# Scores of the block and gated attentions as one full product per batch, from keys laid out with zeros, with two sets in PSUM

## What was changed

The four groups' products of a batch become one of 128 rows by 128 columns. For that ScalarE lays the other operand out (`own_groups_scalar`): per batch four blocks of 32 columns, block g with the rows of group g and zeros elsewhere. A set of scores then fills two banks, 4 batches of 128 columns in each, so two sets fit in banks 0 to 3: in the softmax stages pair u uses banks 0 and 1 or 2 and 3, and TensorE makes the outputs two pairs behind the products instead of one; in the gated stage each pass has its own two banks. In l0x the products that fold the weights of a later stage move behind the attention. The values' outputs and sums read the probabilities in the new order.

```diff
-        def heads_products(pe, masked, other, u, after=None):
-            if after is not None:
-                for g in range(4):
-                    pe.matmul(ps[:, g, 0:2 * P], SELQ[32 * g:32 * g + 32, 0:P], over(after[32 * g:32 * g + 32, :], 1, 8),
-                              start=True, stop=False, skip_group_check=True)
-            for b in range(8):
-                n = 8 * u + b
-                for g in range(4):
-                    m = pe.matmul(ps[:, g, b * Q:(b + 1) * Q], masked[32 * g:32 * g + 32, n, :],
-                                  other[32 * g:32 * g + 32, n * Q:(n + 1) * Q], start=(after is None), stop=True,
-                                  skip_group_check=True)
+        def own_groups(u):
+            return (PTXB[:], PXF)[u // 2][:, u % 2 * T:(u % 2 + 1) * T]
+
+        def own_groups_scalar(act, out, src, sets=1):
+            for g in range(4):
+                m = act.activation(out.rearrange("p (b g q) -> p g b q", g=4, q=Q)[:, g], src.rearrange("p (b q) -> p b q", q=Q),
+                                   ACT.Copy, scale=cst("batch_of")[:, g:g + 1])
+            return m
+
+        def heads_products(pe, bank, masked, other, u, after=None):
+            for i in range(2):
+                if after is not None:
+                    pe.matmul(ps[:, bank + i, :], SELQ[0:Q, 0:P], over(after[0:Q, :], 1, 16), start=True, stop=False,
+                              skip_group_check=True)
+                for b in range(4):
+                    c = (4 * i + b) * P
+                    m = pe.matmul(ps[:, bank + i, b * P:(b + 1) * P], masked[:, 8 * u + 4 * i + b, :], other[:, c:c + P],
+                                  start=(after is None), stop=True, skip_group_check=True)
             return m
...
-        def heads_tensor(pe, name, keys, vtile):
-            for u in range(PAIRS + 1):
+        def heads_tensor(pe, name, vtile):
+            for u in range(PAIRS + 2):
                 if u < PAIRS:
                     pe.wait_ge(sem(name + "_masked"), since(name + "_masked", 2 * u + 2))
-                    if u >= 1:
-                        pe.wait_ge(sem(name + "_s_read"), since(name + "_s_read", u))
-                    heads_products(pe, MASKED, keys, u, CAUSB).then_inc(sem(name + "_scores"), 1)
+                    pe.wait_ge(sem(name + "_ot"), since(name + "_ot", u + 1))
+                    if u >= 2:
+                        pe.wait_ge(sem(name + "_s_read"), since(name + "_s_read", u - 1))
+                    heads_products(pe, 2 * (u % 2), MASKED, own_groups(u), u, CAUSB).then_inc(sem(name + "_scores"), 1)
                     if u + 1 < PAIRS:
                         vtile(u + 1)
-                if u >= 1:
-                    n = u - 1
+                if u >= 2:
+                    n = u - 2
...
@@ l0a_tensor
                     pe.wait_ge(sem("l0a_masked"), since("l0a_masked", 2 * u + 2))
+                    pe.wait_ge(sem("l0a_ot"), since("l0a_ot", OWN_FIRST[u]))
                     if u >= 1:
-                        pe.wait_ge(sem("l0b_pt"), since("l0b_pt", u))
-                    heads_products(pe, MASKED, A0, u).then_inc(sem("l0a_scores"), 1)
+                        pe.wait_ge(sem("l0a_pt"), since("l0a_pt", u))
+                    heads_products(pe, 0, MASKED, first_own(u), u).then_inc(sem("l0a_scores"), 1)
...
                     pe.wait_ge(sem("l0b_masked"), since("l0b_masked", 2 * u + 2))
-                    pe.wait_ge(sem("l0a_pt"), since("l0a_pt", u + 1))
-                    if u == 0:
-                        pe.wait_ge(sem("l0a_q2"), since("l0a_q2", 1))
-                    heads_products(pe, MASKEDB, A4, u).then_inc(sem("l0b_scores"), 1)
+                    pe.wait_ge(sem("l0a_ot"), since("l0a_ot", OWN_SECOND[u]))
+                    if u >= 1:
+                        pe.wait_ge(sem("l0b_pt"), since("l0b_pt", u))
+                    heads_products(pe, 2, MASKEDB, second_own(u), u).then_inc(sem("l0b_scores"), 1)
...
@@ l3a_scalar
-            heads_scalar(act, "l3a", lambda u: None)
+
+            def own(u):
+                act.wait_ge(sem("l3a_kn"), since("l3a_kn", u // 2 + 1))
+                own_groups_scalar(act, own_groups(u), A4[:, 2 * u * P:(2 * u + 2) * P]).then_inc(sem("l3a_ot"), 1)
+
+            own(0)
+            own(1)
+            heads_scalar(act, "l3a", lambda u: own(u + 1) if u < PAIRS - 1 else None)
```

More of the change, by code:

```diff
@@ L147 @@
     "q_copied": [(n, 2) for n in ("l0x_qc", "l1f_qc", "l2a_qc", "l2f_xl", "l3a_qc")],
-    "k_copied": [(n, 3 if n == "l2f_xp" else 2) for n in ("l0x_kc", "l2a_kc", "l2f_xp", "l3a_kc")],
+    "k_copied": [(n, 3 if n == "l2f_xp" else 2) for n in ("l2a_kc", "l2f_xp", "l3a_kc")],
     "out_projected": [(n, 5 if n.endswith("_ou") else 2) for n in ("l0x_out", "l0a_out", "l1x_ou", "l1a_out", "l1f_out", "l2a_out",
@@ L556, in heads_values_scalar @@
             return m
-        def heads_products(pe, masked, other, u, after=None):
-            if after is not None:
-                for g in range(4):
-                    pe.matmul(ps[:, g, 0:2 * P], SELQ[32 * g:32 * g + 32, 0:P], over(after[32 * g:32 * g + 32, :], 1, 8),
-                              start=True, stop=False, skip_group_check=True)
-            for b in range(8):
-                n = 8 * u + b
-                for g in range(4):
-                    m = pe.matmul(ps[:, g, b * Q:(b + 1) * Q], masked[32 * g:32 * g + 32, n, :],
-                                  other[32 * g:32 * g + 32, n * Q:(n + 1) * Q], start=(after is None), stop=True,
-                                  skip_group_check=True)
+        PXF = PX[:].rearrange("p r g k -> p (r g k)")
+        def own_groups(u):
[14 more added lines that the diff above has]
+                                  start=(after is None), stop=True, skip_group_check=True)
             return m
@@ L576, in heads_outputs @@
                     m = pe.matmul(ps[32 * g:32 * g + 32, bank, b * Q:(b + 1) * Q], values[:, b, 32 * g:32 * g + 32],
-                                  pt[:, (8 * g + b) * Q:(8 * g + b + 1) * Q], start=True, stop=True)
+                                  pt[:, (4 * b + g) * Q:(4 * b + g + 1) * Q], start=True, stop=True)
             return m
@@ L581, in heads_sums @@
             for g in range(4):
-                m = pe.matmul(ps[32 * g:32 * g + 32, bank, 2 * P:4 * P], cst("own_head")[:, 0:32], pt[:, g * 2 * P:(g + 1) * 2 * P],
+                m = pe.matmul(ps[32 * g:32 * g + 32, bank, 2 * P:4 * P], cst("own_head")[:, 0:32],
+                              pt.rearrange("p (b g q) -> p g b q", g=4, q=Q)[:, g],
                               start=True, stop=True)
@@ L616, in heads_vector @@
                 if u < PAIRS:
-                    s4 = ps[:, 0:4, 0:2 * P].rearrange("p g (b k) -> p g b k", k=Q)
-                    sm = SMH[:, u % 2].rearrange("p (g b k) -> p g b k", g=4, k=Q)
-                    mx = ST[:, 0, 0:32].rearrange("p (g b) -> p g b", g=4)
+                    bank = 2 * (u % 2)
+                    s4 = ps[:, bank:bank + 2, :].rearrange("p i (c k) -> p i c k", k=Q)
+                    sm = SMH[:, u % 2].rearrange("p (i c k) -> p i c k", i=2, k=Q)
+                    mx = ST[:, 0, 32 * (u % 2):32 * (u % 2) + 32].rearrange("p (i c) -> p i c", i=2)
                     dve.wait_ge(sem(name + "_scores"), since(name + "_scores", u + 1))
@@ L643, in vtile @@
                 if u == 1:
+                    pe.wait_ge(sem("l0x_ot"), since("l0x_ot", 4))
                     pe.wait_ge(sem("l0x_qc"), since("l0x_qc", 2))
@@ L653, in l0x_tensor @@
             ln_tensor(pe, 0)
-            project(pe, w("L0_xattn_Wq"), XN, (6, 7), "l0x_q", [("xn_ready", 1), ("l0x_kc", 1)])
+            project(pe, w("L0_xattn_Wq"), XN, (2, 3), "l0x_q", [("xn_ready", 1)])
+            pe.wait_ge(sem("bias_causal"), since("bias_causal", 1))
+            heads_tensor(pe, "l0x", vtile)
+            pe.wait_ge(sem("l0x_vs"), since("l0x_vs", 3))
             pe.wait_ge(sem("ld_w1"), since("ld_w1", 16))
@@ L659, in l0x_tensor @@
             for i, (c, bias) in enumerate((("q", "L1_xattn_bq"), ("k", "L1_xattn_bk"))):
-                pe.matmul(ps[:, 5, i * P:(i + 1) * P], w("L1_xattn_w" + c), HEADS[:, i, :], start=True, stop=True)
-                m = pe.matmul(ps[:, 5, 2 * P + i:2 * P + i + 1], HEADS[:, i, :], vec(bias), start=True, stop=True)
+                pe.matmul(ps[:, 6, i * P:(i + 1) * P], w("L1_xattn_w" + c), HEADS[:, i, :], start=True, stop=True)
+                m = pe.matmul(ps[:, 6, 2 * P + i:2 * P + i + 1], HEADS[:, i, :], vec(bias), start=True, stop=True)
             m.then_inc(sem("heads_folded"), 1)
-            pe.wait_ge(sem("bias_causal"), since("bias_causal", 1))
-            heads_tensor(pe, "l0x", A3, vtile)
             for h in HALVES:
@@ L672, in vtile, with own @@
                 heads_values_scalar(act, VBD[:, 8 * u:8 * u + 8, :], 6 + u % 2 if u else 4).then_inc(sem("l0x_vs"), 1)
+            def own(h):
+                act.wait_ge(sem("l0x_k"), since("l0x_k", h + 1))
```

(61 more changed lines are left out.)

## The computation

```python
# L0 cross attention: causal softmax over the first 32 tokens of ctx; L3 attention: the same on x, q and k normed by head
dot  = jnp.where(causal, jnp.einsum('bqhs,bkhs->bhqk', q, k) * scale, -jnp.inf)
out  = jnp.einsum('bhqk,bkhs->bqhs', jax.nn.softmax(dot, axis=-1), v)
# L0 attention: gated, linear, no softmax: scores are kept where key <= query, in two passes,
# the second of which takes the differences of the first pass's outputs as its values
```

## Where the time went without the edit

| what | before |
|---|---|
| median of three runs | 987.08 us |
| the profiled execution | 980.43 us, span 978.6 us |
| TensorE matmuls busy | 814.8 us, 83% |
| VectorE busy | 580.7 us, 59% |
| ScalarE busy | 348.8 us, 36% |
| GpSimd busy | 206.3 us, 21% |
| mean granted TensorE clock | 0.857 |
| L0 cross attention, score products to output projection | 23.4 to 62.7 us |
| gated attention, first score products to last outputs | 90.5 to 138 us |
| L3 attention, score products to output projection | 797.5 to 837.6 us |

### Profiler output for the unedited kernel

How to read it: one execution, slowest core, us unless ns; L and a number is a source line. 1 busy time by engine, 2 the same in 40 slices (tenths; PEclk the granted TensorE clock), 3 DMA queues, 4 the chain that set the end, 5 groups by cost and what they waited for, 6 DMA issues and landing times.

```text
span 978.6 us, 25924 instructions
## 1 busy us (share of the span) xinstructions
PE 814.8 (83%) x11454; PEld 494.6 (51%) x11454; DVE 580.7 (59%) x976; ACT 348.8 (36%) x565; POOL 206.3 (21%) x253
## 2 busy tenths in 40 slices
PE   5776889999899998686864279899999765899998
PEld 3645864444677665353333246576565444344443
DVE  2466338782566677638858864566767456615332
ACT  3324126542444333425232123234333421353441
POOL 2208005653124532000005000033443040000000
PEclk9567569999999998778577579999999855899999
DMA  6020020361220000500540005230000400021000
GB/s 237 3 82 3 3 68 1 125 222 44 65 66 3 3 3 6 191 2 1 173 169 5 2 1 177 75 98 2 3 2 2 174 2 1 23 88 64 22 0 22
DMA packets 22594, 54.68 MB, mean 56 GB/s; under 512 B 4145, under 2 KB 6970, under 8 KB 22226
## 3 DMA queue, kind: packets, MB, share of 16 engines
q1 hardware_dynamic: 22482, 53.02, 16.0%
HBM read 52.39 MB, written 0.62 MB: 54 GB/s over the span
## 4 chain that ended last, share of the span: by engine, by line
PE 69%; DVE 19%; DVEq 4%; ACT 3%; issue 2%; SPq 2%; DMA 1%
PE ps L1301 6%; PE ps L2458 6%; PE ps L2441 6%; PE ps L568 5%; PE ps L1333 3%; PE ps L1237 3%; PE ps L1194 3%; PE ps L1021 3%; PE ps L1000 3%; PE ps L1006 3%; PE ps L363 3%; PE ps L1198 3%; PE ps L409 2%; PE ps L317 2%; DVE PTXB L1842 1%
## 5 line engine op out<-in xcount | busy, mean ns | idle before, releaser
L1320 ACT ACTIVATE PTXB<-ps 128x1024 f32<-128x1024 f32 x64 | 65.5, 1024 | 101.1 <-PE ps L1312 51.6
L1243 DVE TENSOR_REDUCE RX<-ps 128x4 f32<-128x1028 f32 x64 | 78.6, 1228 | 24.5 <-PE ps L1237 24.1
L1301 PE MATMUL ps<-SHARED 64*128 64x256 f32 x512 | 72.6, 400 | 3.4 <-ACT PTXB L1320 3.0
L2494 ACT ACTIVATE SHARED<-ps,BIAS 128x512 f32<-128x512 f32 x72 | 49.1, 687 | 61.5 <-PE ps L2458 51.6
L1138 POOL TENSOR_TENSOR SHARED<-SCRATCH 128x512 f32<-128x512 f32 x36 | 49.7, 1399 | 85.9 <-ACT SCRATCH L1056 85.9
L1359 POOL TENSOR_TENSOR SHARED<-SCRATCH,CST 128x1024 f32<-128x1024 f32 x16 | 31.8, 1998 | 137.3 <-DVE SCRATCH L2352 110.7
L2441 PE MATMUL ps<-XN,TURNS 128*128 128x512 f32 x128 | 60.7, 603 | 0.0
L1301 PEld LDWEIGHTS ps<-SHARED 64*128 64x128 f32 x512 | 47.3, 186 | 25.7 <-issue 20.6
L2458 PE MATMUL ps<-SHARED,TURNS 128*128 128x512 f32 x128 | 59.6, 593 | 0.5 <-ACT SHARED L2494 0.5
L425 POOL TENSOR_TENSOR SHARED<-SCRATCH,CST 128x512 f32<-128x512 f32 x32 | 43.4, 1389 | 48.3 <-DVEq L2414 26.0
L375 ACT ACTIVATE SCRATCH<-SCRATCH 128x512 f32<-128x512 f32 x28 | 17.6, 629 | 91.7 <-DVE SCRATCH L385 91.7
(11 more groups left out here) (451 smaller groups left out, 1619.6 us busy)
## 6 DMA issues: line engine op xcount, KB each, us to landing
PTXB<-in_ctx SPq DMA_DIRECT2D x32, 257.0 KB, 2.7
TURNS<-in_l2f_w SPq DMA_DIRECT2D x16, 512.0 KB, 5.7
TURNS<-in_ctx SPq DMA_DIRECT2D x8, 514.0 KB, 3.7
TURNS<-in_ctx_tok SPq DMA_DIRECT2D x8, 512.0 KB, 4.7
TURNS<-in_l3f_w SPq DMA_DIRECT2D x1, 3584.0 KB, 12.5
TURNS<-in_l0f_w SPq DMA_DIRECT2D x2, 1536.0 KB, 7.9
PX<-combine_rows SPq DMA_DIRECT2D x6, 512.0 KB, 3.9
TOK<-combine_rows SPq DMA_DIRECT2D x6, 512.0 KB, 4.9
```

The costliest lines, as they stand in the source:

```text
L1243: dve.tensor_reduce(NEGMAX[:, 4 * b:4 * b + 4], ps[:, 0:4, 0:KEYS], AX.X, ALU.max, negate=True).then_inc(sem(n + "_mx"), 1)
L1301: pe.matmul(ps[:, 4 + r, c * 2 * P:(c + 1) * 2 * P], KALL[64 * r:64 * r + 64, b, c * P:(c + 1) * P], QB[64 * r:64 * r + 64, b % 16, :], st ...
L1320: act.activation(PTX[:, b % 2], ps[:, 4:6, :], ACT.Exp).then_inc(sem(n + "_ex"), 1)
L2494: act.activation(half(UNIT3[:, n % 8], h), ps[:, 2 * (n % 2) + h, :], ACT.Gelu, bias=BIAS3[:, n // 4, n % 4:n % 4 + 1]).then_inc(sem("l3f_ ...
```

## Expected

It took the softmax stages as bound by waits on VectorE and ScalarE, the gated stage by TensorE at its lower clock. Savings of 9 us in each softmax stage and 11 us gated, 29 of 987 us, gave 958 us, range 940 to 978.

## Timing with the edit

The edit saved 3.8% of the run time.

The kernel after takes 949.84 us (median of 947.46 to 952.07), against 987.93 us before (median of four, the three of above and one more): a ratio of 0.9621, with a 95% interval of 0.9583 to 0.9659, so 38 us are saved. The traced execution took 951.53 us, with a span of 949.7 us.

The account below looks back on a forecast made before the run.

Parts of the forecast that it names:

- the sum: All three attention stages: at full clock 9 us saved in each softmax stage and 11 us in the gated, together 29 us.
- the rival: Attention stages: clock stays half, 16 product sets cost 1 us more each, late spreads eat savings; 993 us (within 1%: 0.09).
- The new products at full clock: Attention stages: a pair's 16 full products take 2.4 us at full clock, 4.4 us at half, against 2.0 and 3.3 us.
- the waits between products go: Softmax stages: a second set of scores removes TensorE's waits; period about 6 us instead of 9.3, 9 us saved in each.
- The gated attention: Gated stage, TensorE nearly always busy at the lower clock: about 10.5 us to about 7.5 us a pair, 11 us over four.
- The L3 attention: Last softmax stage: at full clock a period of about 6 us instead of 9.3, so 9 us saved.
- The spreads: Attention stages: 16 added spreads by ScalarE, each about 1.55 us, mostly in its idle time.

## Afterwards

### Why the prediction was right, and where its sizes were off

The forecast was 958 us in a range of 940 to 978 us, with 29 us saved; 949.84 us were measured, 38 us saved. The direction held, and the mechanism did in the gated and the L0 cross attention. In the L3 attention the clock was not the full one that the sum took, the terms of two stages were mis-sized, and the rival's sum was wrong.

**The main cause.** Two things together: products that use all 128 rows, with which TensorE's granted clock is higher in the two attentions at the start (0.86 instead of 0.51 and 0.89 instead of 0.56), and a second set of scores, which takes VectorE's reading out of TensorE's way: ahead of the second pair's products of the L0 cross attention TensorE waited 1.73 us for VectorE in the kernel before, 1.70 us with one set, and not at all with two. With one set of scores, all else as in the kernel after, the kernel takes 982.26 us, so 32 of the 38 us are gone. With both sets but products of only 32 rows, which leave out three quarters of the heads, it takes 966.12 us, so 16 us are gone. They are worth different things in different stages. In the gated attention, which TensorE bounds (busy for 38.8 of 48.6 us before), the stretch from the first score products to the output projection is 48.6 us before, 45.1 us with two sets and 32 rows, 39.6 us with 128 rows and one set, and 33.0 us with both. In the L0 cross attention, which waits for VectorE, the stretch from the first score products to the last outputs is 36.9 us before, 29.1 us with two sets and 32 rows, 42.0 us with 128 rows and one set, and 26.0 us with both: the full products alone are a loss there. So they are in the L3 attention, whose whole stage takes 74.0 us before, 82.1 us with 128 rows and one set, and 70.7 and 69.0 us with both. There 32 rows with two sets take 68.9 us, so the whole gain of that stage is the second set's.

**The new products at full clock: mostly right, but for the L3 attention.** The sum takes its new periods at full clock. That was the author's estimate: no row of the trace before shows at which clock they would run, and no run shows full clock for all of them. Products of 128 rows by 128 columns ran at either clock before, 256 records in groups of four with 0.61 us a group at 1.00 (249 to 252 us), but also twelve records in a row at 0.50 (85.95 to 88.50 us). What the runs showed in its place is a mean of 0.86 in the L0 cross attention, of 0.89 in the gated attention, and 0.50 in the L3 attention from 770 to 793 us. In the gated attention it was 0.56 before, and 0.52 with products of 32 rows and otherwise the same instructions. In that run TensorE's records filled 10.00 of 10 us and the clock was 0.50, so a timeline without gaps did not raise it here.

**That the waits between products go: right.** In the L0 cross attention pairs start 3.5 to 5 us apart instead of up to 9.3 us. The forecast of 9 us saved there came as 10 to 11 us.

**The gated attention: put at 11 us saved, gave 16.7 us** (966.53 us with that attention alone put back). The new period of a pair, of both passes together, was put at 7.5 us and came as 5.35 to 6.43 us. One part of it is the price of a full product: 16 records were put at 2.4 us at full clock, from products of the same size elsewhere in the kernel, and took 2.05 us, which makes 0.7 us a period. Those products come in groups of four records, 0.61 us a group, so that the duration of the last one (0.274 us, against a pace of 0.152 us) counts in a price worked out from so few; the eight records of half a pair take 1.16 us. At half clock, too, the new price was put too high (4.4 us, against 4.16 us for two such halves), and the old one too low (3.3 us, from a row that holds 56 of the 64 records; all 64 take 3.47 us, 3.64 us in the gated attention). The other part is that TensorE, taken as nearly always busy there, was busy for 38.8 of 48.6 us: the waits between the sets, 0.42 us and more, are mostly gone. And the clock speeds up more than these products: a group of 64 records of outputs or values takes 0.76 us at 1.00, and took 1.08 us at 0.50. How much of this the 7.5 us already held, the forecast doesn't say.

**The L3 attention: too much.** It was put at 9 us, like the L0 cross attention, and gave 3 to 5 us by two traces of each kernel. Its scores run the same code, but TensorE's clock was at 0.50 from 770 to 793 us, so half a pair took 2.08 us instead of 1.16 us for most of the stage. Besides, its first scores came 33.1 and 33.3 us behind the norm instead of 30.8 us, where some 1 us is a longer wait, now for ScalarE's first spread. With two added products of 128 rows in TensorE's wait ahead of the scores the first pairs ran at full clock and the stage took 65.1 us instead of 69.0 and 70.7 us; the whole moved by 1.8 us, within the spread, so what the clock costs there isn't settled.

**The total: near by luck in part.** By the traced stages the change gives 30 and 34 us, near the forecast 29 us because the two errors go against each other: 5.7 us too little for the gated attention, 4 to 6 us too much for L3. The other 4 to 8 us of the timed 38 us the traces place in no stage that the change touches. Untouched stages alone differ by 5.5 us between the two traces of the kernel before, so where these 4 to 8 us belong stays open.

**The rival: its sum failed.** It said that with the clock at half all would end at 993 us, since each of 16 sets of products then costs 1 us more and the late spreads eat what the second set saves; by its own terms 16 us more than 987 us would be 1003 us. The L3 attention had the clock at half for most of its products, and there a pair took twice 2.08 us against 3.47 us before, so more indeed; yet the stage got shorter, from 74.0 us to 70.7 and 69.0 us. With products of 32 rows the clock was at half in the gated attention, each set took 3.78 us against 3.64 us, and the time was 966.12 us. The second set shortens the L0 cross attention at either clock: 29.1 us at 0.63 and 26.0 us at 0.86, against 36.9 us at 0.51 before. What would have lost the gain is to leave it out: without it the kernel is within half a per cent of the kernel before.

**The spreads: right that they mostly lie beside the path.** ScalarE works 24 us more. TensorE waited for a spread in few places: 2.09 us ahead of the gated attention's second products, and 3.33 us ahead of the L3 attention's first, where it waited 2.2 us for VectorE before.

### What to carry to other kernels

A full-array product over operands padded with zeros can beat four packed quarter-row products although it does four times the arithmetic. At full clock both cost about 2 us for eight batches here, at half 4.2 us against 3.5 to 3.6 us; but in the gated attention the full ones ran mostly at the upper clock (a mean of 0.89) and the quarter-row ones mostly at the lower (0.56), and the full ones need half the PSUM banks. That the clock follows isn't sure: in the L3 attention it stayed low (0.50 from 770 to 793 us). Try it where TensorE bounds the stage; where TensorE waits for another engine, spend the freed banks on a second set first, since full products alone made such stretches 5 and 8 us longer. And before a price is taken from a row, look up the granted clock of that stretch, take rows at both levels, and take them from groups as long as those they stand for.

### What the hardware showed beyond what was expected

- With matmuls of 32 rows by 128 columns, between which lay short groups of 128 rows by 32 columns, the clock stayed at its lower level, 0.50, from 90 to 120 us, with hardly a gap (10.00, 10.00 and 9.90 us busy in 10 us each).
- With 128 columns, a product of 32 rows and one of 128 rows cost about the same here at the same clock: 16 records in 2.02 us for both at full clock, 8 records in 1.91 and 2.08 us at half.
- In both traces of the kernel after, the L3 attention's clock stayed at half for some 17 us of nearly gapless work with 128-row products (9.73 us busy in 780 to 790 us). In the gated attention it was at half for some 3 us (0.50 from 86 to 88 us) and back at 1.00 from 90 us in one trace, and at 1.00 all through from 82 to 92 us in the other. With the gated attention put back, the same L3 code had its clock up after some 7 us of products (8 records in 1.16 us at 799.89 us) and down again by 804 us. The L3 stretch has a 32-row product of the mask between every 8 records; the L0 cross attention has that too and its clock rose sooner (0.50 from 23.85 to 25.93 us, 1.00 from 27 to 38 us), so this isn't explained and stays open.
